# A new order of the attention stage and of the seams between stages, with GpSimd subtracting for twelve heads of sixteen

## The edit

Stage A: the reduction to the smallest value of a half is split into two of eight heads. GpSimd now subtracts for the first eight heads, then for four more, and VectorE for the last four; before, each took eight. The orders of all engines within a turn change: the second half's transposes and the product with the values move into the next turn, and the layer norm and the first transposes of an input run one turn further ahead.

Seams: the inputs of the first turn are loaded ahead of the constants; one ScalarE table is loaded at the start instead of after stage A; the memsets of stage C are moved to the start or into the last turn of stage B, the buffers being laid out anew for it; and the common signal `c_go` ahead of stage C, which GpSimd gave after several waits and two memsets, is replaced by separate waits on each engine. Stage D: the layer norm goes from VectorE to ScalarE (GpSimd makes the negated product of mean and factor for it) and runs one tile further ahead.

```diff
-        def dve_softmax(dve, i, half):
+        def dve_low(dve, i, half):
+
             dve.wait_ge(a_masked.sem, a_masked.at(i, 4 * half + 4))
-            dve.tensor_reduce(low[:, half, :], prob[:, half, :, :].rearrange("p g (h t) -> p (g h) t", t=T_CTX),
-                              AX_X, ALU.min).then_inc(a_max.sem, 1)
-            dve.wait_ge(a_max.sem, a_max.at(i, half + 1))
+            for part in range(2):
+                dve.tensor_reduce(low[:, half, 8 * part:8 * part + 8], heads_of(half, part), AX_X, ALU.min).then_inc(a_max.sem, 1)
+
+        def quarter_of(half, m):
+            return prob[:, half, m, :].rearrange("p (h t) -> p h t", t=T_CTX)
+
+        def dve_subtract(dve, i, half):
+            dve.wait_ge(a_max.sem, a_max.at(i, 2 * half + 2))
+            heads = quarter_of(half, 3)
+            dve.tensor_tensor(heads, heads, low[:, half, 12:16].unsqueeze(2).broadcast_to([P, 4, T_CTX]), ALU.subtract) \
+                .then_inc(a_sub.sem, 1)
+
+        def pool_subtract(pool, i, half):
+            pool.wait_ge(a_max.sem, a_max.at(i, 2 * half + 1))
             heads = heads_of(half, 0)
-            dve.tensor_tensor(heads, heads, low[:, half, 0:8].unsqueeze(2).broadcast_to([P, 8, T_CTX]), ALU.subtract) \
-                .then_inc(a_sub.sem, 1)
-
-        def pool_subtract(pool, i, half):
-            pool.wait_ge(a_max.sem, a_max.at(i, half + 1))
-            heads = heads_of(half, 1)
-            pool.tensor_tensor(heads, heads, low[:, half, 8:16].unsqueeze(2).broadcast_to([P, 8, T_CTX]), ALU.subtract) \
+            pool.tensor_tensor(heads, heads, low[:, half, 0:8].unsqueeze(2).broadcast_to([P, 8, T_CTX]), ALU.subtract) \
                 .then_inc(a_psub.sem, 1)
-
-        def act_exp(act, i, half):
-            for part, ready in enumerate((a_sub, a_psub)):
-                act.wait_ge(ready.sem, ready.at(i, half + 1))
-                heads = heads_of(half, part)
-                act.activation(heads, heads, ACT.Exp, scale=-1.0).then_inc(a_exp.sem, 1)
-
-
-
-        def pe_values(pe, i, half, par, first=False, middle=None):
-            def turn_probs(m):
+            pool.wait_ge(a_max.sem, a_max.at(i, 2 * half + 2))
+            heads = quarter_of(half, 2)
+            pool.tensor_tensor(heads, heads, low[:, half, 8:12].unsqueeze(2).broadcast_to([P, 4, T_CTX]), ALU.subtract) \
+                .then_inc(a_psub.sem, 1)
+
+        def act_exp(act, i, half, part):
+            act.wait_ge(a_psub.sem, a_psub.at(i, 2 * half + part + 1))
+            if part == 1:
+                act.wait_ge(a_sub.sem, a_sub.at(i, half + 1))
+            heads = heads_of(half, part)
+            act.activation(heads, heads, ACT.Exp, scale=-1.0).then_inc(a_exp.sem, 1)
...
-        def d_dve_norm(dve, n, par, late=True):
-            dve.wait_ge(d_rp.sem, d_rp.at(n, 1))
-            if late:
-                dve.wait_ge(d_sc.sem, d_sc.at(n - 2, 4))
+        def d_act_norm(act, n, par, first=False):
+            act.wait_ge(d_rp.sem, d_rp.at(n, 3))
+            if not first:
+                act.wait_ge(d_sc.sem, d_sc.at(n - 2, 4))
+            act.sem_inc(stand, 1)
             for q in range(4):
-                dve.tensor_scalar(d_xh[:, par, q, :], acc[:, d_slot(n) * 4 + q, :], d_mv[:, q, 0:1], d_rstd[:, q:q + 1],
-                                  ALU.subtract, ALU.mult).then_inc(d_xn.sem, 1)
+                act.activation(d_xh[:, par, q, :], acc[:, d_slot(n) * 4 + q, :], ACT.Identity, scale=d_rstd[:, q:q + 1],
+                               bias=d_shift[:, 1, q:q + 1]).then_inc(d_xn.sem, 1)
...
             pool_subtract(pool, 0, 0)
 
-            def turn(i, r, par, first=False, late=False, last=False, square=None, split=None, tile=None):
-                if not first:
-                    pool_residual(pool, i - 1, 1)
+            def turn(i, r, par, first=False, late=False, last=False, square=None, split=None, tile=None, total=False):
                 if not late:
                     pool_rstd(pool, i + 2)
                 pool_subtract(pool, i, 1)
+                if not first:
+                    pool_residual(pool, i - 1, 1)
+                if not last:
+                    pool_subtract(pool, i + 1, 0)
+                else:
+                    b_pool_rstd(pool, 0)
+                pool_residual(pool, i, 0)
                 if not late:
                     pool_values(pool, i + 2, par, r + 1)
-                pool_residual(pool, i, 0)
-                if not last:
-                    pool_subtract(pool, i + 1, 0)
                 if split is not None:
                     pool_low(pool, split)
 
             a_turns(pool, turn)
+            b_pool_rstd(pool, 1)
             pool_residual(pool, PAIRS - 1, 1)
-            pool.wait_ge(b_go, 1)
-            b_pool_rstd(pool, 0)
-            b_pool_rstd(pool, 1)
-            pool.memset(gs, 0.0).then_inc(c_gate.sem, 4)
-            pool.memset(mm_sb, 0.0).then_inc(c_m.sem, 4)
-            pool.memset(dtx, 0.0).then_inc(c_dtx.sem, 4)
+            pool.wait_ge(more_in, N_MORE)
             pool_taps(pool, 0)
 
             def b_turn(u, r, par, first=False, last=False):
+                if last:
+                    pool.wait_ge(b_dt.sem, b_dt.at(u, 1))
+                    pool.memset(w_o.bitcast(F32), 0.0).then_inc(c_init.sem, 1)
                 b_pool_zero(pool, u)
                 if not (last or late_turn(u)):
                     b_pool_rstd(pool, u + 2)
 
             b_turns(pool, b_turn)
...
-            pool.wait_ge(b_tk.sem, b_tk.at(TILES - 1, 1))
-            pool.wait_ge(b_sp.sem, b_sp.at(TILES - 1, 4))
-            pool.wait_ge(b_da.sem, b_da.at(TILES - 1, 16))
-            for par in range(2):
-                pool.wait_ge(b_st[par].sem, b_st[par].at(TILES // 2 - 1, 16))
-            pool.memset(y, 0.0).then_inc(c_xd.sem, 4)
-            pool.memset(w_o.bitcast(F32), 0.0).then_inc(c_init.sem, 1)
-            pool.memset(wo_u, 1.0).then_inc(c_init.sem, 1)
-            pool.memset(ones, 1.0).then_inc(c_init.sem, 2)
-            pool.wait_ge(c_init.sem, 4)
-            pool.sem_inc(c_go, 5)
...
-            act_exp(act, 0, 0)
-
-            def turn(i, r, par, first=False, late=False, last=False, square=None, split=None, tile=None):
+            act.wait_ge(more_in, N_MORE)
+
+            def turn(i, r, par, first=False, late=False, last=False, square=None, split=None, tile=None, total=False):
+                if not first:
+                    act_copy_probs(act, i - 1, 1, 0)
+                    act_copy_probs(act, i - 1, 1, 1)
+                act_exp(act, i, 0, 0)
                 if not last:
                     act_front_x(act, i + 1)
-                act_copy_probs(act, i, 0, first, middle=None if last else lambda: act_front_k(act, i + 1))
-                act_outT(act, i, 0)
-                act_exp(act, i, 1)
-                if not late:
-                    act_norm(act, i + 2)
-                act_copy_probs(act, i, 1)
-                act_outT(act, i, 1)
+                if not first:
+                    act_outT(act, i - 1, 1)
+                act_exp(act, i, 0, 1)
+                act_copy_probs(act, i, 0, 0, first)
                 if not last:
-                    act_exp(act, i + 1, 0)
+                    act_front_k(act, i + 1)
+                act_copy_probs(act, i, 0, 1, first)
                 if square is not None:
                     act_square(act, square, square, tile, 0)
                 if split is not None:
                     act_scale(act, split, tile, 0)
                     act_high(act, split, first=False)
+                if not late:
+                    act_norm(act, i + 2)
+                act_outT(act, i, 0)
+                act_exp(act, i, 1, 0)
+                act_exp(act, i, 1, 1)
 
             a_turns(act, turn)
-            act.preload_act_table_set("natural_log_exp_and_others")
+            act_copy_probs(act, PAIRS - 1, 1, 0)
+            act_copy_probs(act, PAIRS - 1, 1, 1)
+            act_outT(act, PAIRS - 1, 1)
...
             act.preload_act_table_set("silu_and_others")
-            act.wait_ge(c_go, 5)
+            for par in range(2):
+                act.wait_ge(b_st[par].sem, b_st[par].at(TILES // 2 - 1, 16))
+            act.wait_ge(b_tt.sem, b_tt.at(TILES - 1, 1))
...
+                if not late:
+                    d_act_norm(act, n + 2, par)
...
             dve.wait_ge(consts_in, N_CONSTS)
-            norm_pair(dve, 1)
+            dve.wait_ge(more_in, N_MORE)
             dve_mask(dve, 0, 0, first=True)
-            dve_softmax(dve, 0, 0)
-
-            def turn(i, r, par, first=False, late=False, last=False, square=None, split=None, tile=None):
+            dve_low(dve, 0, 0)
+            dve_subtract(dve, 0, 0)
+
+            def turn(i, r, par, first=False, late=False, last=False, square=None, split=None, tile=None, total=False):
+                if not late:
+                    norm_pair(dve, i + 2)
                 dve_mask(dve, i, 1, first)
```

(156 more changed lines are left out.)

54 lines of the change are left out of this document (25 added, 29 removed).

## The program it belongs to

```python
x = x + xattn(layernorm(x), ctx, ctx, 0, mask)
#   scores = einsum(q, k) / sqrt(16) + mask; probs = softmax(scores); out = einsum(probs, v)
x = x + mamba(layernorm(x), in_proj_w, conv_weight, conv_bias, dt_bias, A_log, D, norm_weight, out_proj_w)
#   proj, conv + silu, scan over time, rms norm per group, silu gate, out projection
x = x + ffn(layernorm(x), router_weight, router_bias, expert_bias)
#   softmax over 64 experts, top 8: flat * sum(w) + w_dense @ expert_bias
```

## Where the time went without the edit

| | us |
|---|---|
| median of 3 runs (lowest, highest) | 3559.23 (3556.74, 3559.40) |
| the profiled execution: its own time | 3560.95 |
| the profiled execution: its span | 3559.2 |
| VectorE busy, 60 to 200 us (140 us; 147 instructions) | 110.30 |
| VectorE busy, 200 to 330 us (130 us; 140 instructions) | 102.99 |
| VectorE busy, 330 to 460 us (130 us; 150 instructions) | 111.12 |
| VectorE busy, 460 to 560 us (100 us; 117 instructions) | 88.57 |
| TensorE, ScalarE, GpSimd busy, 330 to 460 us | 92.80, 92.19, 68.64 |
| TensorE, VectorE, ScalarE, GpSimd busy, 3440 to 3560 us (120 us) | 71.36, 102.88, 46.03, 39.03 |
| TensorE busy in 640 to 680 us, in 680 to 720 us (40 us each) | 15.82, 40.00 |

### One profiled run, no edit

The page is one execution under the profiler, slowest core; times in us unless marked ns, Lnnn a source line. Parts: engine busy times, 40 slices in busy tenths (PEclk is TensorE's granted clock), DMA queues, the critical chain, the costliest instruction groups (busy, mean ns, idle before and its releaser), DMA issues. The chain is left out here.

```text
span 3559.2 us, 79867 instructions
## 1 busy us (share of the span) xinstructions
PE 3271.4 (92%) x27964; PEld 1765.9 (50%) x27964; DVE 2847.9 (80%) x4095; ACT 1926.8 (54%) x2907; POOL 840.4 (24%) x604
## 2 busy tenths in 40 slices
PE   6766776699999999999999999999999999999975
PEld 4544554355555555555555555555555555555533
DVE  6878888688787888888877788888888777888878
ACT  5767776555545555555555555555555545555533
POOL 4545553111111112111111111122111111112113
PEclk9888998899999999999999999999999999999987
DMA  2112111432232223223422322233233332422202
GB/s 57 48 56 68 45 43 60 134 103 90 79 114 88 78 84 113 78 84 104 110 89 83 108 90 78 78 108 90 85 89 118 96 83 78 119 78 78 77 22 83
DMA packets 141135, 299.42 MB, mean 84 GB/s; under 512 B 15008, under 2 KB 60704, under 8 KB 131872
## 3 DMA queue, kind: packets, MB, share of 16 engines
q1 hardware_dynamic: 138912, 290.44, 27.7%
q0 software_dynamic: 2176, 8.39, 0.7%
HBM read 247.93 MB, written 50.86 MB: 84 GB/s over the span
## 5 line engine op out<-in xcount | busy, mean ns | idle before, releaser
L789 PE MATMUL bank<-work 128*128 128x512 f16 x7680 | 1729.4, 380 | 0.0
L789 PEld LDWEIGHTS bank<-work 128*128 128x128 f16 x7680 | 737.2, 99 | 875.1 <-issue 2.4
L1046 DVE SCALAR_TENSOR_TENSOR work<-bank,cw,work 128x488 f32<-128x488 f32 (+2 forms) x1152 | 840.7, 730 | 207.6 <-ACT work L929 137.0
L829 PE MATMUL bank<-work 128*128 128x512 f16 x3120 | 708.0, 380 | 2.4 <-DVE acc L1029 2.4
L934 ACT ACTIVATE work<-work 128x512 f32<-128x512 f32 x384 | 241.7, 629 | 706.8 <-DVE work L1046 706.4
L929 ACT ACTIVATE work<-bank,cb,cw 128x512 f32<-128x512 f32 x384 | 297.4, 775 | 598.6 <-PE bank L789 598.6
L272 POOL TENSOR_TENSOR work<-work 128x896 f16<-128x896 f32 x72 | 153.7, 2135 | 1796.6 <-ACT work L267 1796.6
L829 PEld LDWEIGHTS bank<-work 128*128 128x128 f16 x3120 | 305.9, 98 | 329.3 <-issue 6.4
L1059 DVE TENSOR_TENSOR_SCAN work<-work,eye 128x512 f32<-128x512 f32 x256 | 402.4, 1593 | 0.0
L1029 DVE SCALAR_TENSOR_TENSOR acc<-bank,work,acc 128x512 f32 x260 | 194.0, 746 | 215.1 <-PE bank L829 215.0
L1052 DVE TENSOR_TENSOR work<-bank,dt_tok 128x512 f32<-128x512 f32 x256 | 175.3, 685 | 89.0 <-PE bank L853 89.0
(11 more groups left out here) (146 smaller groups left out, 3571.1 us busy)
## 6 DMA issues: line engine op xcount, KB each, us to landing
work<-in_w_all SPq DMA_DIRECT2D x154, 448.0 KB, 4.4
work<-xt SPq DMA_DIRECT2D x64, 1024.0 KB, 4.8
work<-da SPq DMA_DIRECT2D x128, 512.0 KB, 7.0
w_split<-work SPq DMA_DIRECT2D x72, 320.0 KB, 7.1
work<-w_split SPq DMA_DIRECT2D x24, 512.0 KB, 4.3
wo_split<-work SPq DMA_DIRECT2D x72, 128.0 KB, 7.5
acc<-in_x SPq DMA_DIRECT2D x32, 256.0 KB, 3.3
work<-w_split SPq DMA_DIRECT2D x8, 1024.0 KB, 5.8
```

The lines of the kernel that those rows point to most:

```text
L789: mm = pe.matmul(b[:, :], w_g[:, w_part, n, k, :], xT[:, par, x_part, k, :], start=s == 0, stop=s == len(steps) - 1)
L829: mm = pe.matmul(bank[6 + q % 2][:, :], yn[:, y_part, t, q * P:(q + 1) * P], w_o[:, w_part, t, :], start=s == 0, stop=s == len(steps) - 1)
L1046: dve.scalar_tensor_tensor(out=o[:, :, s:], in0=h[:, :, 0:SEQ - s], scalar=cw[:, bass.ds(i, 1), tap], in1=o[:, :, s:], op0=ALU.mult, op1=A ...
```

## On the chip

Faster: a run takes 2.9% less time than it did.

The changed kernel takes 3453.61 us (median of four runs, 3452.39 to 3455.58), beside 3559.32 us before (four runs, 3556.74 to 3559.8): the ratio is 0.9705, with a 95% interval of 0.9688 to 0.9722. The profiled execution took 3455.58 us, with a span of 3453.6 us.

What follows compares the result with a forecast made beforehand. The prediction held that no engine is full in stage A, VectorE coming nearest, its idle time coming from the engines' orders. Gains of 55 + 12 + 4 + 16 = 87 us gave 3472 us, range 3430 to 3515.

Steps and rivals of the forecast that it cites:

- A turn of 16.5 us that falls to 14.8: Stage A: a turn, of which VectorE works 14.1 us, shortens from 16.5 to about 14.8 us.
- VectorE's floor: Stage A: VectorE's work in a turn after the change, some 13.2 us, which the turn was not expected to reach.
- 1.4 us a turn off VectorE by halving two subtractions of 1.42 us, and 0.2 back: Stage A: halved subtractions save VectorE about 1.4 us a turn; the second reduction returns perhaps 0.2.
- 55 us for stage A: Stage A: the gain taken over its 32 turns, 55 us.
- as much or a little more: Stage A: turns with squares or splits, 18.1 and 17.6 us long, should gain at least as much as the others.
- GpSimd's longer subtraction would lengthen a turn if one half's chain binds it, to 3604 us: Stage A: 1.2 us more in each of 64 halves adds 77 us, ending at 3604; slower had chance 0.05.
- the later use of the second half: Stage A: it gives each chain from scores to transposes a whole turn; no separate size.
- 12 us at the seam to stage C for dropping the common signal: Seam to stage C: without the common signal, ScalarE's first convolution starts some 12 us earlier.
- 4 us for the start and the seam of A and B: Kernel start and the seam other than stage C's: together a gain of about 4 us.
- 16 us in stage D: Stage D: the norm leaving VectorE, 28 of its 103 busy us, gains 16 us, as the logits-and-choice chain remains.
- That stage C stays: Stage C: its time was expected not to change.
- The sum of 87 us: Whole kernel: total gain from stage A, the start, the seams and stage D, giving 3472 us.

## Looking back

### Why the prediction was right

The change made the kernel 105.7 us faster (3559.3 to 3453.6 us), and its main cause is stage A, the attention, with 56.5 us. The new order of the engines took away most of VectorE's waits: in a turn without extra work VectorE stood idle for 2.00 us before and 0.65 after. But in the new order, with the reduction split in two, each of VectorE's subtractions waits for GpSimd's, and VectorE's smaller share of the subtraction (four heads of sixteen instead of eight) undoes what that costs. Neither gives the gain alone. With the new order and the old share stage A gained 28.7 us; with the old order and the new share it lost 18.7 us; with both it gained 56.5.

The forecast came near by luck as well as by the mechanism: several terms were off, and the errors partly cancelled.

- **A turn of 16.5 us that falls to 14.8, by its terms 0.9 us from less work on VectorE (14.1 to 13.2 us) and 0.8 from shorter waits: right in sum, wrong in its parts.** A turn without extra work fell from 16.03 to 14.50 us, of which VectorE's busy time gave 0.19 (14.03 to 13.84) and its idle time 1.35. The prediction did not expect VectorE's floor to be reached; the turn came within 0.65 us of it. The floor of 13.2 us is also not what its terms give: 14.1 less 1.4 plus 0.2 is 12.9.
- **1.4 us a turn off VectorE by halving two subtractions of 1.42 us, and 0.2 back: mis-sized.** A subtraction on VectorE that begins while GpSimd works ends 0.54 us (four heads) or 1.08 us (eight heads) after GpSimd's instruction, and only that work halves. Alone it takes 1.22 us for eight heads, as it often did before, and 0.69 for four. In the new order, with the reduction split in two, GpSimd was always first, so VectorE's subtraction took 1.61 us with the old share and 1.08 with the new: two make 1.07 us a turn against the old share, and 0.7 against the 1.42 of before. The split reduction gave back 0.3 us a turn (two of 1.214 us for one of 2.281, twice).
- **55 us for stage A: right in size by luck.** The turns with squares, put at "as much or a little more" than 1.7 us of gain, went from 17.1 to 14.4 us on average. One turn fell from 22.9 to 15.5 us (16.6 with the new order and the old share), as the sum over the squares, for which VectorE had waited 5.57 us, was moved into a turn; the prediction has no term for it. The turns with splits of weights gained little: mostly 18.1 to 20.0 us before and 17.7 to 19.1 after. ScalarE's part of a split had moved ahead in its turn, in front of the weights' landing, and stood some 4 us for them; put back to the turn's end, that part alone made the kernel 11.6 us faster than the changed one.
- **That GpSimd's longer subtraction would lengthen a turn if one half's chain binds it, to 3604 us: did not happen in the changed kernel, but the mechanism is real.** In the old order the new share made the kernel 18.5 us slower, as ScalarE's exponentials waited for GpSimd 17.8 us in 100, beside 10.9 before. In the changed kernel that wait is 1.1 us in 100: the later use of the second half, as the prediction said, gives the chain room.
- **12 us at the seam to stage C for dropping the common signal: right in size (13.1), half right in cause.** With the signal and its memsets put back, 5.9 us of the 13.1 returned. The other 7 stayed; there GpSimd goes on 6.4 us after the last store is asked for instead of 13.1, most likely because the loads that stood ahead of that store are made earlier, which was not tried by itself.
- **4 us for the start and the seam of A and B: too little, 18.0.** The first mask came 5.8 us sooner: the first input is asked for at 0.94 us instead of 5.48, where it stood behind the constants, and ScalarE's table of 1.28 us is loaded before that input lands. At the seam 12.2 us went. VectorE takes the statistics and the norm of stage B's first tile ahead of the last division of stage A (at 502.0 and 506.7 us, the division at 512.3), where before both came after it. And the norm of the second tile took 6.80 us before, beside 1.9 in the others, while GpSimd cleared buffers of stage C; the changed kernel does that at the start. This is read from the timelines; no run takes these steps apart.
- **16 us in stage D: too much, 10.3.** About half of the 28 us of the norm on VectorE was a wait: four of its instructions took 1.91 us when GpSimd stood idle, which makes 13.4 us for seven tiles, and 5.05 us while GpSimd added for 4.17 us. On ScalarE the norm now stands ahead of the exponentials, for which VectorE waits 22.9 us in the eight tiles. With the norm back on VectorE the kernel was 12.1 us slower.
- **That stage C stays: off by 7.6 us.** Each of its tiles is a little shorter: 42.42 us instead of 42.50 from its second group on, by the starts of the weights' sums. Putting back the signal at its start left the stage at 2746.4 us. All five kernels with the new layout of its buffers took 2745.7 to 2746.7 us, the two with the old one 2753.6 and 2754.3. The layout wasn't tried by itself; the cause is open.

The sum of 87 us was 19 us short of what came: the start, the seams and stage C gave 23 us more than the 16 that were put for them, stage A 1.5 more, and stage D 6 less.

### What to carry to other kernels

Where no engine is full but one comes near, look first at what it waits for: taking work off it paid here only once the waits were out (27.8 us in the new order), and in the old order the same shift of work to another engine made the kernel 18.5 us slower. Size a shift between VectorE and GpSimd by the bare work, since a row's mean on either can hold a wait for the other; compare the starts and ends of both engines in the timeline. When an engine's order changes, follow each DMA that the order was waiting for: here a step that was moved ahead of its load cost 11.6 us.

### What the runs showed of the hardware

When VectorE waits for an instruction that runs on GpSimd, the profile shows no idle time but a longer instruction on VectorE. The subtraction of stage A, with two tensor inputs, ended 0.54 us after GpSimd's whenever it began during it. More instructions than that one are met by the wait. The timeline of the kernel before, in stage D, VectorE and then GpSimd:

```profile
3441.29 1.91 DVE L1260 TENSOR_SCALAR work<-acc,work 128x512 f32<-128x512 f32 x4
...
3467.75 5.05 DVE L1260 TENSOR_SCALAR work<-acc,work 128x512 f32 x4
```

```profile
3467.43 4.17 POOL L1301 TENSOR_TENSOR acc<-acc,work 128x1024 f32 x2
```

```profile
587.12 6.80 DVE L581 TENSOR_SCALAR work<-acc,work 128x512 f32<-128x512 f32 x4
```

```profile
585.27 3.51 POOL L1503 MEMSET work<- 128x4096 f32 x1
588.72 1.81 POOL L1504 MEMSET work<- 128x2048 f32 x1
590.47 1.81 POOL L1505 MEMSET work<- 128x2048 f32 x1
```

The reduction of stage A (L392) was not lengthened: it took 1.214 us with either share, though GpSimd's subtraction began while it ran, and eight pairs of reductions in the changed kernel that began during another instruction of GpSimd (1.90 us) took 2.34 or 2.35 us, like the pairs that did not. The Trainium skill, page "SBUF — State Buffer", section "Who interferes with whom", has both: VectorE's scalar operations can use the port that it shares with GpSimd, when their operands meet some conditions, and its reductions never contend on this chip.

The granted clock of TensorE rose from 0.85 to 1.00 in 60 to 160 us with the waits gone, at the same 73 busy us of 100. In the turns without extra work it is not what made them shorter: over seven of them it was 0.92 before and 0.92 with the new order and the old share, where VectorE's idle time had already fallen from 2.00 to 0.65 us a turn; and from there to the changed kernel, at 1.00, a turn lost 1.07 us, which is just what VectorE's busy time lost.
